# A two-layer vision transformer with soft slots on one core: short rows of the slot inputs in one product, and a new order at the quad's border

### What does this kernel compute?

```python
h = tok_ref(x, ...)                                  # 32 images, 36 patches + 1 class token = 37 tokens, 192 channels
h = layernorm(h + L0_attn(h))                        # 12 heads of 16 channels, softmax over the 37 tokens
h = layernorm(h + L0_ffn(h))
h = layernorm(h + L1_attn(h))
h = layernorm(h + L1_ffn(h))

def L0_ffn(x):                                       # soft mixture of 64 slots
    xn  = rms_norm(x, norm_weight)
    tok = l2_normalize(xn)
    sl  = l2_normalize(slots) * scale[:, None]
    logits     = einsum('sd,btd->bst', sl, tok)
    dispatch_w = softmax(logits, axis=-1)            # over the tokens
    combine_w  = softmax(logits, axis=-2)            # over the slots
    y = einsum('btd,bst->bsd', xn, dispatch_w)       # the slot inputs
    y = gelu(einsum('sio,bsi->bso', fc1_weight, y) + fc1_bias)
    y = einsum('sio,bsi->bso', fc2_weight, y) + fc2_bias
    return einsum('bsd,bst->btd', y, combine_w)
```

### Which lines change?

The short rows of a slot input are made on both partitions of a pair at once: `xn_pair` now holds each short channel twice, one product of 64 columns replaces two accumulating ones of 32, `y_short` has a row for each slot, and the mask in `stage` picks the partition as before. The slot-side logits take the four pairs of a quad in one product. In `front`, the rows turned back (`h_t` to token rows) go ahead of queries and keys, on TensorE and on ScalarE. `slot_inputs(q - 1)` goes behind `front(q + 1)` on TensorE and uses PSUM banks 4 and 5 in place of 7 and 6; ScalarE takes them in the next quad behind its first exponential, and TensorE's first turn of probabilities waits for that. The fourth scores go ahead of the first mix, on TensorE and on VectorE. The cut lines lower a count of constants from 6 to 5 and drop the memset of `xn_pair`.

```diff
--- before.py
+++ after.py
@@ -120,7 +120,7 @@
         w_patch = tenant(early, 128, PC * QB * T, [PC, D])
         k_heads0 = tenant(early, FH, PC * QB * T + PC * D, [1, 2, QB, HH, T])
         y_tall = tenant(early, 128, PC * QB * T + PC * D + KH, [SLOTS, B])
-        y_short = tenant(early, 128, PC * QB * T + PC * D + KH + SLOTS * B, [SLOTS // 2, B])
+        y_short = tenant(early, 128, PC * QB * T + PC * D + KH + SLOTS * B, [SLOTS, B])
 
         fc1_tall = tenant(stream, 128, 0, [2, GS, HID])
         fc1_short = tenant(stream, 128, 2 * TALL, [2, GS // 2, HID])
@@ -217,7 +217,7 @@
         tok = h_out
         xn_q = [xn, h_in]
 
-        xn_pair = tenant(work, 128, shared + 2 * QB * H_STRIDE + 2 * QT, [QP, 130])
+        xn_pair = tenant(work, 128, shared + 2 * QB * H_STRIDE + 2 * QT, [QP, 128])
 
         r = Tenants(stream, 2 * (TALL + SHORT + FC2 + HID))
         cw2 = r([128, QP, SLOTS])
@@ -399,6 +399,8 @@
             if maps == 1:
 
                 pe.wait_ge(s_hin, nth(it, 2, 2))
+                if u == 0 and it >= 2:
+                    pe.wait_ge(s_yt, 2 * it)
                 if u:
                     pe.wait_ge(L["probs_t"], nth(it, QP, u))
             for hp in range(HH):
@@ -794,7 +796,7 @@
                          y_tall[:, ds(it * 2 * GS + u * GS, GS), :].rearrange("p s b -> p (s b)")).then_inc(s_yr, 1)
                 for a in range(2):
                     act.activation(short_ring[:, u, a * 2 * B:(a + 1) * 2 * B],
-                                   y_short[:, ds(it * GS + u * (GS // 2), GS // 2), :].rearrange("p s b -> p (s b)"),
+                                   y_short[:, ds(it * 2 * GS + u * GS + a * (GS // 2), GS // 2), :].rearrange("p s b -> p (s b)"),
                                    ACT.Copy, scale=pair_rows[:, a:a + 1]).then_inc(s_yr, 1)
 
             def active(it, u):
...
@@ -1120,14 +1121,11 @@
 
         def l0_pe(pe):
             pe.wait_ge(s_prep_misc, PREP_MISC)
-            pe.wait_ge(s_consts, 6)
+            pe.wait_ge(s_consts, 5)
 
             def front(q):
 
-                if q >= 1:
-                    pe.wait_ge(L0["shifted"], QP * q)
-                    pe.wait_ge(L0["normed"], QP * q)
-                pe_qk(pe, L0, q, (0,), w_q0, w_k0)
+                pe.wait_ge(L0["h_t"], QP * (q + 1))
                 if q >= 1:
 
                     pe.wait_ge(L0["probs_t"], QP * q)
@@ -1138,9 +1136,16 @@
                                           ident[0:FH, 0:FH])
                     if j % 2:
                         mm.then_inc(L0["h_turned"], 1)
+                if q >= 1:
+                    pe.wait_ge(L0["shifted"], QP * q)
+                    pe.wait_ge(L0["normed"], QP * q)
                 if q >= 2:
 
-                    pe.wait_ge(s_yt, 2 + 2 * (q - 1))
+                    pe.wait_ge(s_dt, q - 1)
+                pe_qk(pe, L0, q, (0,), w_q0, w_k0)
+                if q >= 2:
+
+                    pe.wait_ge(s_ct, q - 1)
                 pe_v(pe, L0, q, 1, w_v0)
 
             def tok_rows(q):
@@ -1162,12 +1167,11 @@
                         mm = pe.matmul(P[0:ROWS, 7, j * SLOTS:(j + 1) * SLOTS], tok_t[:, j, kc, :], slots_t[:, kc, :],
                                        start=(kc == 0), stop=(kc == 1), skip_group_check=True)
                 mm.then_inc(s_lg, 1)
-                for j in range(QP):
-                    for e in range(2):
-                        for kc in range(2):
-                            mm = pe.matmul(P[64 * e:64 * e + SLOTS, 7, QP * SLOTS + j * T:QP * SLOTS + (j + 1) * T], slots_t[:, kc, :],
-                                           tok_t[:, j, kc, 64 * e:64 * e + T],
-                                           start=(kc == 0), stop=(kc == 1), skip_group_check=True)
+                for e in range(2):
+                    for kc in range(2):
+                        mm = pe.matmul(P[64 * e:64 * e + SLOTS, 7, QP * SLOTS:QP * SLOTS + QP * T], slots_t[:, kc, :],
+                                       tok_t[:, :, kc, 64 * e:64 * e + T],
+                                       start=(kc == 0), stop=(kc == 1), skip_group_check=True)
                 mm.then_inc(s_lt, 1)
 
             def turn_weights(q):
@@ -1190,19 +1194,18 @@
                 pe.wait_ge(s_ct, q + 1)
                 if q + 2 < QUADS:
 
-                    pe.wait_ge(L0["h_t"], QP * (q + 2) + QP)
+                    pe.wait_ge(s_hin, 2 * (q + 3))
+                elif q + 1 == QUADS:
+                    pe.wait_ge(s_yt, 2 + 2 * q)
                 for e in range(2):
                     rows = slice(64 * e, 64 * e + T)
                     for j in range(QP):
                         pe.matmul(P[:, y_bank(e), j * SLOTS:(j + 1) * SLOTS], xn_q[q % 2][rows, j, 0:128],
                                   disp[rows, j, :], start=True, stop=True, skip_group_check=True)
                     for j in range(QP):
-                        at = QP * SLOTS + j * (SLOTS // 2)
-                        for a in range(2):
-
-                            mm = pe.matmul(P[:, y_bank(e), at:at + SLOTS // 2], xn_pair[rows, j, 1 - a:129 - a],
-                                           disp[rows, j, :].rearrange("t (g a s) -> t a g s", a=2, s=2)[:, a],
-                                           start=(a == 0), stop=(a == 1), skip_group_check=True)
+                        at = (QP + j) * SLOTS
+                        mm = pe.matmul(P[:, y_bank(e), at:at + SLOTS], xn_pair[rows, j, :], disp[rows, j, :],
+                                       start=True, stop=True, skip_group_check=True)
                     mm.then_inc(s_y, 1)
 
             def next_half(q, mc):
@@ -1234,8 +1237,8 @@
                 if q:
                     logits(q - 1)
                 pe_turn_probs(pe, L0, q, 1, 1)
+                pe_scores(pe, L0, q, 1, 3, k_heads0)
                 pe_mix(pe, L0, q, 1, 0)
-                pe_scores(pe, L0, q, 1, 3, k_heads0)
                 if more:
                     next_half(q + 1, 0)
                 pe_turn_probs(pe, L0, q, 1, 2)
@@ -1247,11 +1250,10 @@
                 if more:
                     next_half(q + 1, 1)
                 pe_mix(pe, L0, q, 1, 3)
+                if more:
+                    front(q + 1)
                 if q:
                     slot_inputs(q - 1)
-                if more:
-                    front(q + 1)
-            pe.wait_ge(s_yt, 2 + 2 * (QUADS - 1))
             tok_rows(QUADS - 1)
             logits(QUADS - 1)
             turn_weights(QUADS - 1)
@@ -1267,10 +1269,10 @@
 
         def y_bank(e):
 
-            return 7 - e
+            return 4 + e
 
         def take_y(copy, q, e):
-            for y, at, n in ((y_tall, 0, SLOTS), (y_short, QP * SLOTS, SLOTS // 2)):
+            for y, at, n in ((y_tall, 0, SLOTS), (y_short, QP * SLOTS, SLOTS)):
                 dst = y[:, :, q * QB:(q + 1) * QB].rearrange("p s (j e) -> p e j s", e=2)[:, e]
                 ins = copy(dst, P[:, y_bank(e), at:at + QP * n].rearrange("p (j s) -> p j s", j=QP))
             ins.then_inc(s_yt, 1)
@@ -1386,8 +1388,8 @@
                 dve_softmax(dve, L0, q, 1, 2)
                 if q:
                     shares(q - 1)
+                dve_softmax(dve, L0, q, 1, 3)
                 mixed(q, 0)
-                dve_softmax(dve, L0, q, 1, 3)
                 if more:
                     embedded(q + 1, 0)
                 if q:
@@ -1410,14 +1412,14 @@
 
         def l0_act(act):
             act.wait_ge(s_prep_misc, PREP_MISC)
-            act.wait_ge(s_consts, 6)
+            act.wait_ge(s_consts, 5)
 
             def front(q):
-                act_q(act, L0, q, 1, (0,), bias_qm, k_heads0)
                 for g in range(2):
                     act.wait_ge(L0["h_turned"], 2 * q + g + 1)
                     act.copy(h_first(q)[0:ROWS, 2 * g:2 * g + 2, :].rearrange("p j d -> p (j d)"),
                              P[0:ROWS, 4 + g, 0:2 * D]).then_inc(s_hin, 1)
+                act_q(act, L0, q, 1, (0,), bias_qm, k_heads0)
 
             def rows(q):
                 for g in range(2):
@@ -1446,6 +1448,8 @@
             front(0)
             for q in range(QUADS):
                 act_exp(act, L0, q, 1, 0)
+                if q >= 2:
+                    slot_rows(q - 2)
                 if q:
                     rows(q - 1)
                 act_exp(act, L0, q, 1, 1)
@@ -1459,9 +1463,9 @@
                 act_probs_t(act, L0, q, 1, 3)
                 if q:
                     combine_rows(q - 1)
-                    slot_rows(q - 1)
                 if q + 1 < QUADS:
                     front(q + 1)
+            slot_rows(QUADS - 2)
             rows(QUADS - 1)
             exps(QUADS - 1)
             combine_rows(QUADS - 1)
@@ -1494,8 +1498,8 @@
                 if q:
 
                     settle(pool, s_y, 2 * q)
-                pool.tensor_copy(xn_pair[0:ROWS, :, 1:129].rearrange("p j (r a) -> p j r a", a=2)[:, :, :, 0],
-                                 xn_q[q % 2][0:ROWS, :, 128:D]).then_inc(s_xp, 1)
```

(5 more changed lines are left out.)

### What did one profiled run look like?

How to read it: one execution, slowest core, us unless ns; L and a number is a source line. 1 busy time by engine, 2 the same in 40 slices (tenths; PEclk the granted TensorE clock), 3 DMA queues, 4 the chain that set the end, 5 groups by cost and what they waited for, 6 DMA issues and landing times.

```text
span 982.2 us, 18929 instructions
## 1 busy us (share of the span) xinstructions
PE 789.0 (80%) x6600; PEld 454.4 (46%) x6600; DVE 554.1 (56%) x1517; ACT 372.3 (38%) x791; POOL 118.7 (12%) x146
## 2 busy tenths in 40 slices
PE   5989999889687975549889897543599989989992
PEld 3667777764333332326667666211233333333331
DVE  5666464511101011058586857688587767848785
ACT  0431313113202110014433343233477667857770
POOL 0030221312122100030111010133100000000002
PEclk9977777559979798759798989765599999989996
DMA  8511000008999999790000000551300000000001
GB/s 302 234 38 38 1 1 1 2 11 352 423 426 423 405 424 425 148 117 5 1 2 1 0 1 1 148 74 35 90 1 2 2 1 1 1 2 1 1 1 38
DMA packets 25022, 102.66 MB, mean 105 GB/s; under 512 B 3551, under 2 KB 14755, under 8 KB 20723
## 3 DMA queue, kind: packets, MB, share of 16 engines
q1 hardware_dynamic: 23894, 98.37, 29.6%
q0 software_dynamic: 1056, 3.44, 0.9%
HBM read 93.08 MB, written 5.07 MB: 100 GB/s over the span
## 4 chain that ended last, share of the span: by engine, by line
PE 59%; DVE 17%; DMA 12%; issue 6%; ACT 2%; POOL 1%; DVEq 0%; SPq 0%; POOLq 0%; ACTq 0%
DMA stream<-in_fc_dram 12%; PE P L1630 8%; PE P L1605 8%; PE P L1614 7%; PE P L349 6%; PE P L421 3%; PE P L775 3%; PE P L392 3%; PE P L1203 2%; PE P L1113 2%; PE P L405 2%; PE P L1623 2%; PE P L374 2%; DVE work L1745 2%; DVE work L585 1%
## 5 line engine op out<-in xcount | busy, mean ns | idle before, releaser
L1772 DVE TENSOR_TENSOR work<-work,P 128x396 f32<-128x396 f32 x384 | 192.9, 561 | 65.7 <-PE P L1614 45.5
L1701 ACT ACTIVATE work<-P 128x396 f32<-128x396 f32 x384 | 178.4, 500 | 57.4 <-PE P L1605 54.7
L1605 PE MATMUL P<-stream 99*128 x384 | 129.4, 340 | 12.3 <-ACT work L1701 10.6
L1614 PE MATMUL P<-early,middle 96*128 x384 | 129.8, 339 | 0.6 <-DVE work L1772 0.6
L1630 PE MATMUL P<-work 128*32 128x396 f32 x768 | 84.5, 508 | 0.0
L1605 PEld LDWEIGHTS P<-stream 99*128 99x128 bf16 x384 | 37.8, 98 | 100.7 <-ACT work L1701 54.4
L802 ACT ACTIVATE work<-P 128x768 f32<-128x768 f32 x16 | 13.0, 811 | 154.4 <-PE P L757 154.4
L817 DVE COPY work<-P 128x768 f32<-128x768 f32 x16 | 15.3, 957 | 96.3 <-PE P L765 96.3
L496 ACT ACTIVATE work<-work 101x444 f32<-101x444 f32 x48 | 28.1, 585 | 107.0 <-DVE work L491 107.0
L590 POOL TENSOR_SCALAR work<-work 101x4 f32<-101x4 f32 x12 | 2.8, 229 | 507.2 <-DVE work L580 507.2
L1614 PEld LDWEIGHTS P<-early,middle 96*128 96x128 bf16 x384 | 37.9, 99 | 35.4 <-DVE work L1772 17.4
(11 more groups left out here) (226 smaller groups left out, 1310.3 us busy)
## 6 DMA issues: line engine op xcount, KB each, us to landing
stream<-in_fc_dram SPq DMA_DIRECT2D x16, 2304.0 KB
stream<-in_fc_dram SPq DMA_DIRECT2D x16, 1536.0 KB, 18.5
stream<-in_fc_dram SPq DMA_DIRECT2D x16, 768.0 KB, 19.9
early<-stream SPq DMA_DIRECT2D x36, 99.0 KB, 2.3
early<-in_patches_dram SPq DMA_DIRECT2D x4, 888.0 KB, 5.2
stream<-w_dram SPq DMA_DIRECT2D x6, 512.0 KB
work<-in_w_dram SPq DMA_DIRECT2D x1, 2048.0 KB, 8.1
stream<-z_dram SPq DMA_DIRECT2D x6, 297.0 KB, 10.0
```

Source lines behind the costliest of these rows:

```text
L1605: pe.matmul(P[:, n % 3, 0:TC], w1s[:, seg, i * 128:(i + 1) * 128], zs[:, seg, ds(it * TC, TC)], start=True, stop=True).then_inc(s_u1, 1)
L1614: pe.matmul(P[:, 3 + n % 3, 0:TC], gate_sel[:, c, :], ws[:, 2 * seg + hh, ds(it * TC, TC)], start=True, stop=True).then_inc(s_bc, 1)
L1701: act.activation(act_out[:, n % 4, :], P[:, n % 3, 0:TC], ACT.Gelu_apprx_tanh).then_inc(s_ua, 1)
L1772: dve.tensor_tensor(gated[:, n % 8, :], act_out[:, n % 4, :], P[:, 3 + n % 3, 0:TC], ALU.mult).then_inc(s_ug, 1)
```

### What were the times without the change?

| | before |
|---|---|
| median of 3 runs | 984.77 us (983.34 to 991.55) |
| the profiled execution's own time | 984.07 us |
| its span in the profile | 982.2 us |
| mean granted TensorE clock | 0.838 |
| TensorE busy | 789.0 us (80%) |
| VectorE busy | 554.1 us (56%) |
| ScalarE busy | 372.3 us (38%) |
| GpSimd busy | 118.7 us (12%) |

### Faster or slower?

Change in run time: -0.84%.

The changed kernel takes 976.26 us (median of 18 runs, 969.77 to 983.04), the kernel before 985.72 us (18 runs beside it, 975.85 to 992.61): a ratio of 0.9916, 95% interval 0.9888 to 0.9944, so 9.5 us or 1.0% by the medians.

What follows compares the result with a forecast made beforehand. It took TensorE's in-order stream and its hand-overs to VectorE and ScalarE to set the time where the change acts. Gains 12.5 + 3 + 0.8 + 1 less costs 4 and 1.5 gave 11.8 us, so 973 us, range 966 to 981.

Steps and rivals of the forecast that it cites:

- The product: Short rows of the slot inputs: 128 instructions, 25.3 us, become 64 of the tall form, whose 64 took 12.8: 12.5 us less.
- The wide slot-side logits: Slot-side logits: 128 instructions of 37 columns, 7.0 us, become 32 of 148 columns, estimated 4 us: 3 us less.
- The wait of the last turned tokens for ScalarE's slot copies: On the chain of waits, the last turned tokens' wait for ScalarE's slot copies, 0.81 us, goes away.
- The slot copies between exponential and first turn: From the third quad on, TensorE's first turn of probabilities waits for four ScalarE copies: 2 us in two quads, 4 us added.
- The slot inputs behind queries and keys: Slot inputs move to where TensorE overlapped VectorE's keys, values and first softmax, with little idle to fill: 1.5 us added.
- The turned rows going first: Turned rows ahead of queries and keys hide about 1 us of a wait slot inputs hid before: no gain.
- The early fourth scores: Fourth scores placed earlier, ahead of the first mix, may give 1 us.
- The premise that time won shifts everything behind it: The expert stage starts when the slot inputs end, so time won there should shift everything behind it; no separate size.
- The rival of 987 us: Third-quad stretch and its like in the fourth fall to clock 0.5: 13 us more, about 987 us; no chance of its own.

### Why was the prediction right, and which of its terms were not?

The prediction was 973 us, 966 to 981, faster; measured were 976.26 us. The main cause of the gain is the one product for the short rows: with it alone the kernel took 967.7 us against 985.0, ratio 0.9835, and its trace shows 16.6 us less in the first layer (from the first softmax to the expert stage's first product, 179.1 us before). All the rest of the change took some of that back: with it the first layer is 14.0 us shorter, not 16.6. The prediction's main term was the right one. Three smaller terms that it counted as gains brought nothing, and one cost was set too high.

**The product: 12.5 us forecast, 16.6 measured.** The mechanism was right and the size too small. Two products of 32 columns and one of 64 load the same 128 weight columns each time, and an instruction costs about the same: at half clock 16 of the narrow ones took 3.36 us on the chain (210 ns each) and 8 of the wide ones 1.71 us (214 ns each). Half the instructions is half the time, and the two groups together fell by 13.4 us. The forecast left out the clock: with less work in the border into the fourth quad, queries and keys there took 6.86 us for 8.14 and the values 2.87 for 5.29. The Trainium skill, page "TensorE: Matmul & The Clock Gate", section "LDWEIGHTS (loading the stationary operand)", has a weight load's time follow the columns of the weights and not their rows. No run here varies the rows; the columns of the weights are 128 in both forms, and the pace was the same too, 210 and 214 ns.

**The wide slot-side logits: 3 us forecast, none measured.** This step failed. With one product for the four pairs of a quad, TensorE's time in them fell by 2.0 us, 7.0 to 5.0, but the first layer took 162.7 us with them and 162.5 without, both with the new product. The token-side logits ahead of them ran at half clock in the fourth quad, 2.91 us where they had 1.57, in a stretch granted 0.58 where it had 0.97. What the edit took from one group, the clock took from its neighbours.

**The wait of the last turned tokens for ScalarE's slot copies: 0.8 us forecast, none measured.** The copies are gone from the chain there, but the wait is not: TensorE was idle for 0.90 us ahead of these tokens and now is for 0.95 us, as VectorE's tokens end last. This step failed too, since it left out what would release TensorE next.

**The slot copies between exponential and first turn: 4 us of cost forecast.** Both waits are there, 1.9 us each, but with the copies ahead of the exponential the way from the third quad's softmax to the expert stage fell by only 1.3 us, from 93.41 to 92.15. TensorE's own scores and transposes fill most of that time, so in the first layer the cost was 1.3 us and not 4. Timed, the kernel with the copies ahead took 968.3 us, more than 1.3 us below the changed kernel, though the intervals of the two ratios overlap; its profile has 3.2 us less in the expert stage and 8.7 us less in the second layer's first quad, and whether the copies' place has a part in that is open.

**The slot inputs behind queries and keys: 1.5 us of cost forecast, little idle to fill.** The sign held, though the mechanism had a part that was missed. The borders did become much shorter, 13.5 us each for 19.5 and 23.4, with less work in them and with queries and keys in 4.2 us at full clock. The stretches behind them then ran at 0.50 and 0.61, where they had 0.73 and 1.00, and gave it back. With the other edits in place, the old border's first layer is 162.8 us and the new one's 165.1: the new border with its copies costs 2.3 us, where the prediction had 5.5. Without the other edits it gains 2.3 us in the first layer and nothing in the time (987.4 us, ratio 1.0032, interval 0.9988 to 1.0076). The turned rows going first were forecast to bring nothing, and brought nothing: with queries and keys first again the kernel took 973.6 us.

**The early fourth scores: 1 us forecast.** With them and the wide logits the first layer took 162.8 us, with the wide logits alone 162.7: nothing.

**The sum: 11.8 us forecast; 14.0 us in the first layer, 9.5 us in the time.** A product's gain set too low and a copies' cost set too high made up for the three terms that brought nothing, so that the total came this close is in part luck. The premise that time won shifts everything behind it held only in part. In the profiled execution the expert stage took 2.4 us more and the second layer's first quad 8.6 us more, and the start 1.5 us. That quad shows a clock of 0.50 from 445 to 465 us, where it was 1.00 before, and steps of 5.2 us that took 2.9. Among the changed kernel's 18 runs the eight shortest (969.8 to 973.9 us) have a mean clock of 0.832 to 0.839, and the six longest (981.1 to 983.0 us) one of 0.818 to 0.824. The kernel before spreads alike: of 19 runs, twelve at 0.832 to 0.840 took 976.8 to 985.6 us, and seven at 0.817 to 0.824 took 984.7 to 993.0. That the six longest lose their 8 us in that same quad is an inference from the one profile. What sets it off is open: it came with the new border alone and with product and wide logits too, and not in the five other profiles.

**The rival of 987 us** had the work beside VectorE's keys, values and first softmax, at full clock before, fall to half clock ahead of the third quad and of the fourth, 13 us more. For the fourth quad that misread the kernel before, where this work already ran at 0.52 (in the line, stretch, length and each engine's busy us stand first, then the granted clock, the DMA share and GB/s):

```profile
154.00:162.00 8.00, 8.00 (x84) 7.22 (x85) 5.30 (x11) 1.81 (x5) 0.00 (x0) 0.52 0.00 0
```

In the changed kernel it ran at 0.79 (100.2 to 109.7 us) and 1.00 (142.3 to 151.8 us). What fell to 0.50 and 0.61 were the stretches right behind it, and the whole borders had risen from 0.74 and 0.56 to 0.90 and 1.00, which the rival left out.

### What carries over to other kernels?

Count TensorE's instructions before its columns where the moving side is short: doubling 32 columns to 64 cost nothing, and half the instructions in one group gave 16.6 us of 179, some of it through the clock. Test each part of a bundled change alone, for here one edit gained all, and the others gained nothing or cost. When a wait is to be removed, look for what ends next: 0.90 us for one engine became 0.95 us for another. When spans disagree with timed medians, cut the traces at fixed marks: 8.6 us in an untouched stage hid most of a gain of 14.

### What did the runs show of the hardware?

- The clock can stay at half while TensorE is never idle in the profile: from 445 to 465 us of the changed kernel it was busy in 20.00 of 20 us and was granted 0.50 all along. In the kernel before it was busy in 10.00 of 10 us from 455 to 465 us too, and was granted 1.00. The Trainium skill, page "TensorE: Matmul & The Clock Gate", section "What's actually happening", says that the throttled state is the default and that activity releases it. Busy time as the profile counts it did not release it here, and doesn't tell the two cases apart.
- Time saved in one group came back in an untouched one through the clock: 2.0 us less in the wide logits, 1.8 us more in the same 64 instructions ahead of them.
- The order of the work changed which stretch got the full clock: in the border into the third quad and behind it, 0.74 then 0.73 before, 0.90 then 0.50 after. With the new border alone, queries and keys took 4.2 us in both borders for 7.5 and 8.1, 7.2 us less together, and the first layer fell by only 2.3 us.
